# Two attention and expert layers on one core: the end of a threshold search moved by half a chunk, and a sum moved from VectorE to GpSimd

**Profile.** How to read it: one execution, slowest core, us unless ns; L and a number is a source line. 1 busy time by engine, 2 the same in 40 slices (tenths; PEclk the granted TensorE clock), 3 DMA queues, 4 the chain that set the end, 5 groups by cost and what they waited for, 6 DMA issues and landing times. The chain is left out here.

```text
span 1227.6 us, 30019 instructions
## 1 busy us (share of the span) xinstructions
PE 1011.1 (82%) x9736; PEld 701.1 (57%) x9738; DVE 831.6 (68%) x2418; ACT 805.8 (66%) x1547; POOL 690.4 (56%) x1016
## 2 busy tenths in 40 slices
PE   5998989899873099999999998952999998995366
PEld 2565555565552077888888886741555555553145
DVE  4678888887874166555665565545999999994800
ACT  4797888888762066666666664633888888985032
POOL 5115656465666236666666765566566677433463
PEclk9999999999995599999999998975999999997579
DMA  5355646464537746667666664434335555322420
GB/s 148 97 160 142 187 133 198 127 187 124 149 117 238 279 156 214 206 208 228 231 205 211 226 221 163 151 90 145 93 100 156 152 143 139 86 72 90 135 76 28
DMA packets 157785, 190.69 MB, mean 155 GB/s; under 512 B 17137, under 2 KB 124308, under 8 KB 152640
## 3 DMA queue, kind: packets, MB, share of 16 engines
q1 hardware_dynamic: 146112, 168.57, 45.9%
q0 software_dynamic: 10624, 20.15, 4.9%
q10 hardware_dynamic: 896, 0.08, 0.1%
HBM read 122.32 MB, written 55.66 MB: 145 GB/s over the span
## 5 line engine op out<-in xcount | busy, mean ns | idle before, releaser
L1557 POOL DMA_INDIRECT y<-ex_ys,ex_xe x156 | 154.0, 987 | 130.0 <-ACT ex_ys L1593 92.6
L1638 DVE TENSOR_TENSOR ex_h<-ex_up,ex_sg 128x512 f32<-128x512 f32 x156 | 104.3, 687 | 152.0 <-ACT ex_sg L1606 152.0
L396 POOL DMA_INDIRECT xe<-at_rows,at_dest x128 | 126.7, 990 | 52.2 <-issue 30.2
L1606 ACT ACTIVATE ex_sg<-ex_gp 128x512 f32<-128x512 f32 x156 | 93.5, 601 | 83.7 <-PE ex_up L1912 83.7
L1582 ACT CAST ex_hh<-ex_h 128x512 fp32r<-128x512 f32 x156 | 95.6, 619 | 44.0 <-DVE ex_h L1638 44.0
L1568 POOL TENSOR_TENSOR ex_hl<-ex_h,ex_hh 128x512 fp32r<-128x512 f32 x78 | 99.5, 1309 | 35.8 <-ACT ex_hh L1582 34.5
L1190 PE MATMUL at_sc<-held_km,at_qt 64*64 64x512 f32 x512 | 93.1, 635 | 20.3 <-DVE at_pr L1058 19.1
L625 ACT ACTIVATE at_pr<-at_pr 128x1024 f32<-128x1024 f32 x64 | 68.5, 1070 | 53.4 <-DVE at_pr L520 53.3
L1200 PEld LDWEIGHTS at_pp<-held_ident,at_pr 128*128 128x128 f32 x512 | 55.6, 142 | 66.7 <-ACT at_pr L1129 66.7
L1129 ACT ACTIVATE at_pr<-at_pr 128x1024 f32<-128x1024 f32 x64 | 67.7, 1058 | 34.0 <-DVE at_pr L1058 33.9
L735 PEld LDWEIGHTS at_pp<-held_ident,at_pr 128*128 128x128 f32 x512 | 54.8, 140 | 60.4 <-ACT at_pr L625 47.7
(11 more groups left out here) (325 smaller groups left out, 2817.5 us busy)
## 6 DMA issues: line engine op xcount, KB each, us to landing
ex_wg<-w SPq DMA_DIRECT2D x39, 1024.0 KB, 5.7
ex_wo<-w SPq DMA_DIRECT2D x39, 512.0 KB, 3.7
w<-at_wout SPq DMA_DIRECT2D x24, 512.0 KB
ex_xe<-xe SPq DMA_DIRECT2D x39, 258.0 KB, 3.5
at_vd<-at_vq SPq DMA_DIRECT2D x64, 128.0 KB
at_vd<-in_ctx SPq DMA_DIRECT2D x32, 256.0 KB, 4.9
at_yq<-y SPq DMA_DIRECT2D x16, 512.0 KB, 5.5
rows<-at_rows SPq DMA_DIRECT2D x16, 512.0 KB, 3.0
```

Source lines behind the costliest of these rows:

```text
L396: nc.gpsimd.indirect_dma_start(xe_d, bass.IndirectOffsetOnAxis(ap=dest[g % 2][:, k, j:j + 1].bitcast(U32), axis=0), rows[g % RR][:, j, k, ...
L1557: nc.gpsimd.indirect_dma_start(y_d, bass.IndirectOffsetOnAxis(ap=xe[n % R][:, j, D:].bitcast(U32), axis=0), ys[n % 2][:, j, :], None, boun ...
L1606: nc.scalar.activation(sg[f % 2][:, :], gp[f % 2][:, :], ACT.Silu).then_inc(silu_done, 1)
L1638: tt(h[n % 2][:, f, :], up[f % 2][:, :], sg[f % 2][:, :], ALU.mult).then_inc(h_done, 1)
```

**Old kernel.**

- time, median of 3 runs: 1227.35 us (1226.96 to 1229.04)
- profiled execution: time, span: 1229.38 us, 1227.6 us
- PE busy: 1011.1 us (82%)
- DVE busy: 831.6 us (68%)
- ACT busy: 805.8 us (66%)
- POOL busy: 690.4 us (56%)

**Computes.**

```python
def _L0_ffn_ref(x, router_weight, ff_pre_act_weight, gate_weight, ff_post_act_weight):
    ...
    topk_probs, selected = jax.lax.top_k(probs, TOPK)
    ...
    weight_order = jnp.argsort(-flat_weights, stable=True)
    grouped_order = jnp.argsort(flat_experts[weight_order], stable=True)
    ...
    slot = jnp.arange(A) - offsets[se]
    keep = slot < capacity
    sw = jnp.where(keep, sw, 0.0)
    token_wsum = jnp.zeros(T, jnp.float32).at[st].add(sw)
    kept_w = sw / jnp.maximum(token_wsum[st], EPS)
    ...
    expert_out = jnp.einsum('ecd,ehd->ech', pre * jax.nn.silu(gate), ff_post_act_weight)
    ...
    updates = eo_flat[dispatch] * kept_w.astype(x.dtype)[:, None]
    out = jnp.zeros((T, DMODEL), x.dtype).at[st].add(updates)

x = x + _L0_xattn_ref(_layernorm(x, axis=-1), ctx_1024, ctx_1024, ...)
x = x + _L0_ffn_ref(_layernorm(x, axis=-1), ...)
x = x + _L1_xattn_ref(_layernorm(x, axis=-1), ctx_1024, ctx_1024)
x = x + _L1_ffn_ref(_layernorm(x, axis=-1), ...)
```

**Modification.** In experts 0 the threshold transpose and the count move from the ends of chunks 32 and 33 to the middles of chunks 33 and 34, with VectorE's steps around them. The tie sums move to the middle and the end of chunk 35, the two copies of ScalarE with them. In attention 1, from the ninth tile on, GpSimd adds the summed expert output to x at the start of its step, in place of VectorE.

```diff
@@ attention1, GpSimd
         for s in range(FIRST, LAST):
+            n = s + ST
+            if has(n) and n >= HEAD:
+                g, j = divmod(n, QUAD)
+                pool.wait_ge(ysum_ready, n + 1 - HEAD)
+                pool.wait_ge(x_in[g % XR], (g // XR + 1) * 16)
+                if n == HEAD:
+                    pool.wait_ge(x2_ready, HEAD)
+                x = xq[:, g % XR, j, :]
+                nc.gpsimd.tensor_tensor(x, x, yq[g % YR][:, j, 0, :], ALU.add).then_inc(x2_ready, 1)
@@ attention1, VectorE
-                dve.wait_ge(x_in[g % XR], (g // XR + 1) * 16)
...
                 if n < HEAD:
+                    dve.wait_ge(x_in[g % XR], (g // XR + 1) * 16)
...
-                else:
-                    dve.wait_ge(ysum_ready, n + 1 - HEAD)
-                    nc.vector.tensor_tensor(x, x, yq[g % YR][:, j, 0, :], ALU.add).then_inc(x2_ready, 1)
@@ experts0, ScalarE
+        def spread_out(half):
+            act.wait_ge(sums_ready, half + 1)
+            nc.scalar.copy(spread[:, 4 * half:4 * half + 4, :], ...).then_inc(spread_ready, 1)
...
                     if n >= 1:
                         evacuate_last(n - 1)
+                    if n == FIRST_BIT + BITS + 2:
+                        spread_out(0)
             high_hidden(n, 2)
             high_hidden(n, 3)
-            if n in (FIRST_BIT + BITS + 1, FIRST_BIT + BITS + 2):
...
+            if n == FIRST_BIT + BITS + 2:
+                spread_out(1)
@@ experts0, VectorE, before the hidden products of chunk n
-                if n == FIRST_BIT + BITS:
-                    keep(1)
-                    keep(2)
                 if n == FIRST_BIT + BITS + 1:
-                    keep(4)
+                    keep(3)
@@ experts0, VectorE, after them
                 if n == FIRST_BIT + BITS:
-                    keep(3)
+                    keep(1)
+                    keep(2)
+                if n == FIRST_BIT + BITS + 1:
+                    keep(4)
@@ experts0, TensorE, search(n), in the middle of chunk n
+            if n == FIRST_BIT + BITS:
+                pe.wait_ge(thr_spread, 1)
+                nc.tensor.transpose(spare[:, 0:P], thr_all[:, :].bitcast(F32), c.ident[:, :]).then_inc(thr_turned, 1)
             if n == FIRST_BIT + BITS + 1:
-                pe.wait_ge(tie_ready, 1)
-            if n in (FIRST_BIT + BITS + 1, FIRST_BIT + BITS + 2):
...
+                pe.wait_ge(cnt_ready, BITS + 1)
+                pe.wait_ge(ranked, 9)
+                nc.tensor.matmul(spare[:, 0:E], c.ones[:, :], cnt[:, :], start=True, stop=True).then_inc(tot_ready, 1)
+            if n == FIRST_BIT + BITS + 2:
+                tie_sums(0)
@@ experts0, TensorE, at the end of chunk n
-            thresholds(n)
+            if n == FIRST_BIT + BITS + 2:
+                tie_sums(1)
```

More of the change, by code:

```diff
@@ L1593, in leave @@
             nc.scalar.copy(ys[n % 2][:, :, :], yp[:, :, :]).then_inc(y_read, 1)
+        def spread_out(half):
+            act.wait_ge(sums_ready, half + 1)
+            nc.scalar.copy(spread[:, 4 * half:4 * half + 4, :], spare[0:TILES, :].rearrange("p (e q) -> p e q", e=4)).then_inc(spread_ready, 1)
         act.wait_ge(diff, 1)
@@ L1611, in _ @@
                         evacuate_last(n - 1)
+                    if n == FIRST_BIT + BITS + 2:
+                        spread_out(0)
             high_hidden(n, 2)
             high_hidden(n, 3)
-            if n in (FIRST_BIT + BITS + 1, FIRST_BIT + BITS + 2):
-                half = n - (FIRST_BIT + BITS + 1)
-                act.wait_ge(sums_ready, half + 1)
-                nc.scalar.copy(spread[:, 4 * half:4 * half + 4, :], spare[0:TILES, :].rearrange("p (e q) -> p e q", e=4)).then_inc(spread_ready, 1)
+            if n == FIRST_BIT + BITS + 2:
+                spread_out(1)
         leave(N - 2)
@@ L1857, in turn_back, with tie_sums @@
             last.then_inc(y_done, 1)
+        def tie_sums(half):
+            pe.wait_ge(tie_ready, 1)
+            pe.wait_ge(ranked, 12)
+            at_least(pe, spread_ready, half)
+            for e in range(4):
+                last = nc.tensor.matmul(spare[0:TILES, e * P:(e + 1) * P], tie[:, 4 * half + e, :], c.ones[:, :], start=True, stop=True)
+            last.then_inc(sums_ready, 1)
         def search(n):
@@ L1888, in search @@
                 last.then_inc(pre_ready, 1)
[L1890 to L1898, removed]
         transposes(0)
```

**Outcome.** New time over old: 0.9914, so faster.

The changed kernel takes 1216.98 us (1215.26 to 1218.17, 4 runs) against 1227.15 us of the kernel before (1226.17 to 1229.04, 4 runs): the ratio is 0.9914, with an interval from 0.9897 to 0.9932, so 10.2 us less. The forecast was 1211.8 us with a range from 1207 to 1219.

What follows compares the result with a forecast made beforehand. TensorE was taken to set the pace in the experts and VectorE, without a gap, in the second attention: 1227.3 - 8.5 (search) - 7 (attention, 8.5 - 1.5) = 1211.8 us, range 1207 to 1219.

Steps and rivals of the forecast that it cites:

- The search: In the experts, TensorE's two waits for VectorE at chunk ends and the clock dip go: 8.5 us gained.
- a difference between chunks, 8.8 us: Experts, middle of chunk 32 to middle of chunk 34: 27.9 us, 8.8 above two chunks, explained by waits and lower clock.
- The attention's start: As the second attention starts, VectorE waits for GpSimd; five or so tiles cost perhaps 1.5 us.
- The attention's steps: Second attention: VectorE loses 0.19 us a step over some 51 steps, 9.7 us at most; 8.5 counted before the start's cost.
- can follow most of it: Second attention: ScalarE idles 29.9 us before 55 exponentials, 0.54 a step, and so can follow most of VectorE's shorter step.
- the forecast saw no gap: In the second attention VectorE was said to run without a gap; a step loses 0.19 us on it.
- The way to a slower kernel: Attention: GpSimd's late norm steps make it set the pace, 1.0 us lost in each of 14 quads, 1233 us; slower 0.02.

**Why the prediction was right, and where its size was wrong.**

**The cause.** The kernel became faster for two reasons that add up. TensorE no longer stands still at the ends of two chunks for VectorE: with the move of the last search products by half a chunk alone the kernel took 1221.9 us instead of 1228.22 (ratio 0.9948). And VectorE, which had no gap in most steps of the second attention, lost an operation there: with the sum on GpSimd alone it took 1224.43 us (ratio 0.9970). Both mechanisms and the direction were right; 15.5 us were forecast and 10.2 came, since both gains were sized too large.

**The search: right mechanism, 8.5 us forecast, 6.4 us measured.** The forecast was that TensorE's waits at the ends of two chunks, and the lower clock behind them, go. It took all that the two chunks cost above two normal ones (27.9 us against 2 x 9.56) for waits and clock dip. That the clock dip belongs to the waits was right: granted 0.60 for 8 us behind the wait before, 1.00 after; with the sum alone moved, the dip stays. But part of the excess stays. From the transposes at the head of chunk 32 to those at the head of chunk 37, it takes 57.5 us before and 50.6 after, where five normal chunks take 47.6. The remaining 3.0 us are the search's products themselves, now in the middle of a chunk, and 1.2 us of waits of TensorE in the chunk after the thresholds. There VectorE takes 3.26 us for two subtractions of hidden rows that take 1.29 us otherwise, as GpSimd is at two such subtractions itself (GpSimd first, then VectorE):

```profile
752.12 2.56 POOL L1574 TENSOR_TENSOR ex_hl<-ex_h,ex_hh 128x512 fp32r<-128x512 f32 x2
...
752.58 3.26 DVE L1653 TENSOR_TENSOR ex_hl<-ex_h,ex_hh 128x512 fp32r<-128x512 f32 x2
```

VectorE's first one takes 2.66 us and ends 0.56 us behind GpSimd's second (755.24 against 754.68); the output products, which read the result, start 0.1 us behind VectorE's second (755.94 and 755.84 us), though the trace names no releaser for them. No run takes this meeting away, so its cost is read from the trace alone. The step that failed is the size of this term: a difference between chunks, 8.8 us, was read as if all but 0.3 us of it were waits and their clock dip. The two profiles differ by some 1 us more at the end of the experts: all of the last twelve output products ran at half clock in the profile of the kernel before (0.63 us a product), six in that of the changed kernel, and none with the added sum left out (0.40 us).

**The attention's start: a cost of 1.5 us forecast, 0.85 measured.** GpSimd paces it, with 2.24 us a tile instead of 1.70; from the first score product to the first reduction it takes 9.88 us instead of 9.03. With the added sum left out it is 8.30 us.

**The attention's steps: 9.7 us forecast "at most" and 8.5 counted, 6.3 measured in the profile of the change (5.7 with the sum alone); 3.7 us in the kernel's time with the sum alone, against 7 counted.** (Of the 5.7 us the start takes back 0.8; some 1 us lies behind the last store, in a stretch that takes 100.1 to 103.2 us over the nine profiles.) VectorE did lose the 0.19 to 0.20 us that its sum took of each step: the shortest steady step fell from 4.08 to 3.88 us. But 37 steady steps went only from 4.173 to 4.060 us on average. The step of the forecast that failed is that ScalarE, idle 0.54 us a step, "can follow most of it", with nothing set down for VectorE's meetings with GpSimd. The idle time was an average, and what took the rest back are meetings (VectorE's sum of two SBUF operands at the same time as an operation of GpSimd) and waits for TensorE, at fixed places of the quad (four tiles, so four steps). VectorE through one quad of the changed kernel:

```profile
937.51 1.27 DVE L1059 TENSOR_REDUCE at_mx<-at_sc 128x8 f32<-128x512 f32 x2
...
940.86 0.54 DVE L1115 TENSOR_TENSOR at_res<-at_on,at_xq 128x128 f32<-128x128 f32 x1
...
941.64 1.27 DVE L1059 TENSOR_REDUCE at_mx<-at_sc 128x8 f32<-128x512 f32 x2
...
945.68 1.27 DVE L1059 TENSOR_REDUCE at_mx<-at_sc 128x8 f32<-128x512 f32 x2
...
948.51 0.26 DVE L1085 RECIPROCAL at_rden<-at_db 128x16 f32<-128x16 f32 x1 [0.21 <-PE at_db L1253]
...
949.34 0.29 DVE L1115 TENSOR_TENSOR at_res<-at_on,at_xq 128x128 f32<-128x128 f32 x1
...
949.87 1.27 DVE L1059 TENSOR_REDUCE at_mx<-at_sc 128x8 f32<-128x512 f32 x2
```

and GpSimd beside it:

```profile
940.38 0.45 POOL L1032 TENSOR_SCALAR at_rows<-at_res,at_rstd,at_shift 128x128 f32<-128x128 f32 x1
940.78 0.46 POOL L1039 TENSOR_TENSOR at_yq<-at_yq 128x128 f32<-128x128 f32 x1
941.32 0.46 POOL L983 TENSOR_TENSOR at_xq<-at_xq,at_yq 128x128 f32<-128x128 f32 x1
```

The same two operations in the kernel before:

```profile
968.93 0.46 POOL L1030 TENSOR_TENSOR at_yq<-at_yq 128x128 f32<-128x128 f32 x1
...
969.21 0.33 DVE L1109 TENSOR_TENSOR at_res<-at_on,at_xq 128x128 f32<-128x128 f32 x1
```

GpSimd's chain of norms starts when VectorE's statistics of a quad are done, and its sum of the two y follows 4.3 us behind. VectorE's sum of attention and x, one step later, used to start when GpSimd's was nearly over, 0.28 us behind its start, and took 0.33 us. With the step 0.2 us shorter it starts 0.08 us behind it and takes 0.54 us, so that this step is 941.64 - 937.51 = 4.13 us, as in the kernel before (4.11). The Trainium skill, page SBUF — State Buffer, section "SBUF: two separate sides", says that VectorE with two operands in SBUF and a GpSimd operation that reads SBUF share a port pair, which the first one holds for its whole instruction; the trace agrees for GpSimd's sum of two y: VectorE's operation ends 0.15 us behind it, at 941.40 against 941.25, and it agrees for the two subtractions of GpSimd in the experts. For GpSimd's products with one tensor operand it does not agree: VectorE's sum that began 0.24 us into such a product of 0.60 us took 0.29 us, as it does alone.

It is not the moved sum that is met in this step: with that sum left out entirely, the mean step stayed at 4.056 us. And the limits stand in for one another. The four steps of a quad in us, of the same quad in each profile, from the starts of VectorE's reductions, the last being the step that also reads the logits:

| step | before | changed | added sum left out | GpSimd's other sum put ahead | ScalarE's copies left out | both of these | ScalarE's copies spread |
|---|---|---|---|---|---|---|---|
| 1 | 4.08 | 3.88 | 3.88 | 3.88 | 3.88 | 3.88 | 3.88 |
| 2 | 4.11 | 4.12 | 4.12 | 3.92 | 4.11 | 3.92 | 4.12 |
| 3 | 4.10 | 4.04 | 4.13 | 4.24 | 3.99 | 3.88 | 4.01 |
| 4 | 4.33 | 4.19 | 4.11 | 4.15 | 4.25 | 4.56 | 4.62 |

Of the 0.20 us a step, the first keeps all, the second nothing (the meeting), the third 0.06 us and the fourth 0.14 (a new and a longer wait for TensorE; the fourth waited 0.15 us already in the kernel before, where the forecast saw no gap). With GpSimd's sum of the two y put ahead of its neighbour the second step loses its meeting, but the third waits for TensorE behind ScalarE's exponential, which the burst of copies makes late. With the copies left out this wait is gone, and two meetings with GpSimd stay (0.52 and 0.40 us). With both, the second and third step are short, and the fourth has a longer wait for TensorE (0.37 us instead of 0.21) and another meeting with GpSimd (0.50 us). In all of these but the last column a quad takes 16.2 to 16.3 us, against 16.6 before; with the copies spread it is 16.6 again, as one copy more stands in ScalarE's way to the fourth step.

**The way to a slower kernel did not happen:** GpSimd's norm steps did not come to pace the attention. GpSimd still waits 2.1 us for VectorE ahead of its norms (4.6 before).

**What stays open.** The step with the logits waits for a chain that takes as long as before the change: ScalarE's exponential, its copies and norm, and TensorE's transposes and products take 4.5 us from VectorE's first aggregate behind the subtraction to its reciprocal one step later (944.02 to 948.51 us; 972.37 to 976.86 in the kernel before). Between 880 and 1040 us it took 4.48 to 4.53 us in all but one quad, in the kernel before, in the changed one, and with GpSimd's sum put ahead, the copies left out, or both. Which link of it would have to be shorter was not tried, nor was a quad without any meeting. Open is also what brings the dip of the clock as the attention ends.

**What to carry to other kernels.**

An operation taken from an engine that has no gap is worth its distance to the next start only until the engine's other operations slide, by the time saved, against the fixed rhythm of a neighbour; look at the steps of a whole period one by one, at which operations with two SBUF operands run at the same time on VectorE and GpSimd, and at the latency chains through the other engines that are just short of the step. An excess of one stretch over a normal one is a bound for what a wait costs, not its size: subtract the work that stays, product by product. When one removed limit changes nothing, put the next one out with it before calling it harmless.

**What was not expected of the hardware.**

VectorE's 128x128 sum of two SBUF tensors took 0.29 us alone. When it began 0.06 to 0.29 us behind a GpSimd sum of two SBUF tensors of the same size (0.46 us), it ended 0.15 us behind that sum's end in every case of the nine profiles, so that it took 0.32 to 0.55 us: the later its start, the cheaper the meeting. GpSimd's one-operand products of that size (0.60 us) held it less: begun 0.03 to 0.15 us into one, it took 0.48 to 0.35 us, and begun 0.22 to 0.3 us into one, 0.29 to 0.30. With ScalarE's copies left out it took 0.39 to 0.41 us in this way at nine tiles. GpSimd's sum was hardly slowed in its turn (0.455 us before, 0.458 after).
